# Two GpSimd subtractions swap places in the attention stage of a quantised transformer layer

## What was changed

In the GpSimd program of every slot the low part of the attention output (`o_low`) is now computed after the low parts of the rotated pieces (`rope_low`), where it was computed before them. Nothing is added or removed, and the programs of the other engines stay as they are. The first two slots of the first unit are not touched.

```diff
                         if h == 1:
                             rope_low(0, 0, "Q3")
                     else:
-                        o_low(n - 2)
                         for V, vpar, piece, bank, taken in made_two_before(U, r, h, slots):
                             if piece != "V":
                                 rope_low(V, vpar, piece)
+                        o_low(n - 2)
                     if first and h == 0:
                         start_rope("Q3")
                     else:
```

## The program it belongs to

```python
q = hidden_states @ _dequant(q_codes, q_scales)      # k and v likewise
q = _rope(q)
k = _rope(k)
scores = jnp.einsum('bhqd,bhkd->bhqk', q, k) * scale + mask[None, None]
attn = jax.nn.softmax(scores, axis=-1)
out = jnp.einsum('bhqk,bhkd->bhqd', attn, v)
return out @ _dequant(o_codes, o_scales)
...
x = x + _layernorm(_L0_attn_ref(_layernorm(x, axis=-1), ...), axis=-1)
x = x + _layernorm(_L0_ffn_ref(_layernorm(x, axis=-1), ...), axis=-1)
```

## Baseline

| | us |
|---|---|
| median of 3 runs (lowest to highest) | 1505.2 (1502.62 to 1510.05) |
| the profiled execution | 1510.05 |
| its span | 1508.2 |
| TensorE (PE) busy in the span | 1427.9 |
| VectorE (DVE) busy | 1097.1 |
| ScalarE (ACT) busy | 994.0 |
| GpSimd (POOL) busy | 991.4 |
| TensorE busy between 300 and 1200 us, a stretch of 900 us in the attention stage | 891.30 |

### Its profile

One profiled execution on the slowest core, in us unless ns is written; L12 is line 12 of the kernel. 1 busy time (PEld: TensorE's weight loads), 2 busy tenths in 40 slices (PEclk: granted clock), 3 DMA queues, 4 the chain that ended last, 5 costly groups with the idle time before them and its releaser, 6 DMA issues.

```text
span 1508.2 us, 38106 instructions
## 1 busy us (share of the span) xinstructions
PE 1427.9 (95%) x11104; PEld 855.7 (57%) x11104; DVE 1097.1 (73%) x2469; ACT 994.0 (66%) x2582; POOL 991.4 (66%) x704
## 2 busy tenths in 40 slices
PE   4789799999999999999999999999999968999998
PEld 2455466666665666566666666666666643454543
DVE  7857477787777777677777777777777786686754
ACT  2576677787777787777778777877777753232321
POOL 3477688878878887788788878888888851110100
PEclk9899899999999999999999999999999987999999
DMA  8379898988989888798898989888988854011000
GB/s 273 68 162 175 167 175 176 169 171 171 165 162 172 171 168 163 154 172 168 167 165 162 169 161 171 166 168 171 170 172 174 156 117 79 20 43 42 15 28 28
DMA packets 522589, 216.77 MB, mean 144 GB/s; under 512 B 478944, under 2 KB 480704, under 8 KB 522432
## 3 DMA queue, kind: packets, MB, share of 16 engines
q1 hardware_dynamic: 519968, 210.53, 70.4%
q0 software_dynamic: 2464, 4.23, 1.5%
HBM read 55.32 MB, written 4.19 MB: 39 GB/s over the span
## 4 chain that ended last, share of the span: by engine, by line
PE 76%; DMA 6%; issue 5%; SPq 4%; DVE 4%; POOL 3%; ACT 2%; DVEq 0%; POOLq 0%; ACTq 0%
PE ps_p L813 7%; PE ps_p L815 7%; PE ps_p L814 7%; PE ps_p L837 6%; PE ps_p L838 6%; PE ps_s L1046 4%; PE ps_s L1047 4%; PE ps_s L850 4%; PE ps_s L852 4%; PE ps_s L851 4%; PE ps_o L866 4%; PE ps_o L867 4%; PE ps_o L868 4%; DMA ot<-o_parts 3%; PE ps_p L1060 2%
## 5 line engine op out<-in xcount | busy, mean ns | idle before, releaser
L511 POOL TENSOR_TENSOR p_lo<-prob,p_hi 128x1280 f16<-128x1280 f32 x128 | 336.3, 2628 | 143.2 <-ACT p_hi L659 127.2
L1137 DVE SCALAR_TENSOR_TENSOR y<-ps_p,wo_scale,y 128x512 f32<-128x512 f32 x512 | 381.2, 745 | 56.6 <-PE ps_p L838 54.9
L650 ACT ACTIVATE prob<-prob,exp_bias 128x512 f32<-128x512 f32 (+3 forms) x512 | 285.5, 558 | 12.5
L1150 DVE CUSTOM_DVE_ANT_0 prob<-ps_s,mask 128x512 f32<-128x512 f32 (+3 forms) x512 | 237.4, 483 | 47.1 <-PE ps_s L852 41.2
L813 PE MATMUL ps_p<-x_hi,w_hi 128*128 128x512 f16 x640 | 244.8, 383 | 3.8 <-DVE x_lo L1105 1.4
L814 PE MATMUL ps_p<-x_lo,w_hi 128*128 128x512 f16 x640 | 244.8, 383 | 0.0
L815 PE MATMUL ps_p<-x_hi,w_lo 128*128 128x512 f16 x640 | 244.5, 382 | 0.0
L837 PE MATMUL ps_p<-ot,wo 128*128 128x512 f16 x512 | 199.1, 389 | 35.0 <-DMA ot<-o_parts 30.3
L866 PE MATMUL ps_o<-v_hi,ffn_w 128*128 128x128 f16 x1280 | 222.0, 220 | 0.3 <-ACT o_f L667 0.3
L867 PE MATMUL ps_o<-v_lo,ffn_w 128*128 128x128 f16 x1280 | 222.0, 220 | 0.0
L868 PE MATMUL ps_o<-v_hi,ffn_w 128*128 128x128 f16 x1280 | 221.9, 219 | 0.0
(11 more groups left out here) (102 smaller groups left out, 2948.3 us busy)
## 6 DMA issues: line engine op xcount, KB each, us to landing
swap<-other SPq DMA_DIRECT2D x320, 128.0 KB, 2.6
w_code<-w_codes SPq DMA_DIRECT2D x36, 384.0 KB, 3.3
w_scale<-w_scales SPq DMA_DIRECT2D x36, 384.0 KB, 4.7
o_code<-o_codes SPq DMA_DIRECT2D x35, 256.0 KB, 3.0
swap<-x SPq DMA_DIRECT2D x16, 256.0 KB, 2.7
out<-z SPq DMA_DIRECT2D x16, 256.0 KB, 2.0
ffn_w<-x SPq DMA_DIRECT2D x3, 1024.0 KB, 9.5
ffn_w<-p_hi SPq DMA_TRANSPOSE x128, 3.5
```

What stands on the lines that cost most here:

```text
L511: pool.tensor_tensor(p_lo[:, :], prob[:, hp, :], p_hi[:, :], ALU.subtract).then_inc(p_lod, 1)
L650: act.activation(prob[:, hp, a:a + w], prob[:, hp, a:a + w], ACT.Exp, bias=exp_bias[:, hp, i:i + 1], scale=-1.0, accum_out=exp_sum[:, hp, ...
L1137: dve.scalar_tensor_tensor(tile, ps_p[:, bank, :], scale, tile, ALU.mult, ALU.add).then_inc(o_add, 1)
L1150: dve.tensor_tensor_reduce(prob[:, hp, P_AT[i]:P_AT[i] + w], ps_s[:, bank, col:col + w], mask[:, S - w:], -SCORE_SCALE, NO_MINIMUM, ALU.ad ...
```

## A guess before measuring

TensorE was taken to bound the attention stage. A loss of 5 to 10 us, less some 3 to 5 us given back, made about +3 us, from 1505 to 1508 us, with a range of 1496 to 1524 us.

## Timing with the edit

The kernel now needs 0.57% more time.

| | before | after |
|---|---|---|
| median us (6 runs each; lowest to highest) | 1507.0 (1502.6 to 1510.1) | 1514.4 (1511.2 to 1515.7) |
| span of the profiled execution, us | 1508.2 | 1513.4 |
| TensorE busy, us | 1427.9 | 1423.1 |
| GpSimd busy, us | 991.4 | 1000.6 |

The ratio is 1.0057, with a 95% interval of 1.0037 to 1.0078: the change costs 0.6%, some 7 to 9 us. Four more executions of the changed kernel on record, the profiled one among them, took 1515.3 to 1518.6 us. The profiled execution before was the slowest of its six, so the two spans show less of the difference than the medians.

What follows compares the result with a forecast made beforehand.

Steps and rivals of the forecast that it cites:

- Main cause: Slot 2: two rope_low delay o_low by 2.24 us; only landings of ot after TensorE wants it cost time.
- What is hidden: GpSimd's 1.54 us wait in slot 1 takes up one rope_low; slot 2 starts 1.12 us earlier, ot still in time.
- The loss in the middle: A third of 31 units pay 0.5 us, a few already late ones 1 to 2 us: 5 to 10 us lost.
- The give-back: Earlier rope_add and earlier slot 2 return some 3 to 5 us of TensorE's 7.9 us of stalls for ot.
- The strongest other side: GpSimd runs ahead in every unit, most ot stalls go: 1494 us; faster by over 0.5% had chance 0.2.

## Review

### Why the prediction came out as it did

The prediction was 1508 us, 3 us above before, in a range of 1496 to 1524 us; the time is 1514.4 against 1507.0 us, 7.4 us above. It gave a change within 0.5% the largest chance, 0.46, and a loss of over 0.5%, which came, 0.34. The main cause and the sum of the loss in the middle units were as it said, the sum in part by luck. The term that it subtracted was wrong, and it left out the ends.

**Main cause.** Attention runs in 32 units of four slots, 0 to 3. The low part of the attention output is what the transposing transfer of `ot` waits for, and TensorE's first output tile in the next slot waits for that transfer. In slot 2 of each unit the change puts two GpSimd subtractions of 1.16 us ahead of it. The issue of the transfer moves from 8.47 to 9.28 us after the start of the slot on average, and TensorE stands in slot 3 of 9 of the 28 units traced (units 3 to 30): the stretch of slot 3 sums to 8.7 us, where it was 1.0 us. With the new order in slot 2 alone the kernel took 1523.6 us, 1.19% above before. With the new order everywhere but in slot 2 it took 1508.4 us, 0.18% above. With all of the change but one of the two subtractions back behind, it took 1509.5 us, 0.21% above. So slot 2 makes most of the loss, and there the second subtraction.

**What is hidden, as predicted.** The prediction said that GpSimd's wait in slot 1 takes up one subtraction, so that slot 2 starts about 1.12 us earlier and half of its delay is hidden. In the traces GpSimd's first instruction for slot 2 starts 3.21 instead of 4.12 us behind the slot's start on TensorE (means of units 3 to 30), 0.91 us earlier. It put the landing of `ot` in the unit that it looked at 0.6 us before the use, still in time. In the 18 units where GpSimd is not late and the landing not slow, the transfer is now issued 8.8 us into the slot and `ot` lands 0.5 to 1.3 us before its use, mostly 0.8. Taking this help away is the run with the new order in slot 2 alone, and it doubled the loss. A reordering that cost 1.19% by itself cost 0.57% with this help.

**The loss in the middle: the sum right, in part by luck.** It said that about a third of 31 units would pay 0.5 us, those in which GpSimd's wait in slot 1 is missing, and a few more 1 to 2 us, 5 to 10 us in all. Measured: 9 of 28 units, and 7.7 us more stretch of slot 3 than before. The kernel with the change in the 28 middle units alone was 0.46% slower. But the nine stretches are 0.5 to 1.3 us, 0.95 us on average, and they have two sources. In five of the nine units GpSimd begins slot 2 late, 3.9 to 5.4 us after its start on TensorE instead of 2.7; these are the kind that the prediction meant. In five, one of them also late, the transfer takes 4.1 to 4.8 us to land, where the prediction reckoned with 3.1 us everywhere. One of these, in the rows of GpSimd, SP and TensorE after the change:

```profile
797.25 1.16 POOL L519 TENSOR_TENSOR o_parts<-o_f,o_parts 128x512 f16<-128x512 f32 x1
798.50 1.23 SPq L400 DMA_TRANSPOSE ot<-o_parts  x1
803.35 0.38 PE L837 MATMUL ps_p<-ot,wo 128*128 128x512 f16 x1 [0.86 <-DMA ot<-o_parts]
```

Issued at 798.50 with the usual delay, it would have landed at 801.6 and in time; it landed at 803.2. Such landings are there before the change too, up to 4.9 us, where the larger slack mostly covers them. What makes them long is not shown.

**The give-back, wrong.** It took 3 to 5 us off for GpSimd running ahead, out of the 7.9 us in which TensorE waited for `ot` between 300 and 1200 us. No gain was measured. The new order in slot 1 alone, which has the earlier start of slot 2 without its cost, measured 0.9997 (0.9987 to 1.0007), 2 us less at most; everywhere but in slot 2 it measured 1.0018. The trace before shows why. In units 3 to 30 TensorE waits 8.0 us for `ot`, and 6.6 of them, in six units, at the start of slot 2, for a transfer issued in slot 1. That issue did not wait for `o_low`. The longest of them, in the rows of GpSimd, SP and TensorE before the change:

```profile
599.03 1.16 POOL L519 TENSOR_TENSOR o_parts<-o_f,o_parts 128x512 f16<-128x512 f32 x1
599.55 1.42 SPq L391 DMA_TRANSPOSE ffn_w<-p_lo  x1
601.25 1.27 SPq L400 DMA_TRANSPOSE ot<-o_parts  x1
606.27 0.58 PE L837 MATMUL ps_p<-ot,wo 128*128 128x512 f16 x1 [2.49 <-DMA ot<-o_parts]
```

`o_low` is done at 600.19, but SP, which sends the transfers in the fixed order p_hi, p_lo, o, is at p_lo until 600.97 and issues the one of `ot` only at 601.25; it lands 4.9 us later. In all six units `o_low` was done 0.6 to 1.5 us before the issue, and SP had finished with p_lo 0.3 us before it. An earlier `o_low` could not end these stalls, and after the change there are still six of them, 5.4 us in all.

**The ends, left out.** In the first unit the transfer out of slot 2 had no slack even before: it was issued at 85.81 us, and TensorE, already standing, started the tile at 89.00. The change moved the issue to 87.94 and the tile to 91.10, and TensorE stood 2.1 us longer over the scores and the tile. Behind that stall its granted clock was 0.50, the 1.2 GHz level, from 92 to 96 us, where it was 1.00 before; slot 3 of that unit ended 4.7 us later. With the change in the first two and last two units alone the kernel was 0.29% slower, 4.6 us. In its trace slot 3 of the first unit has the same stall, and from the start of that slot to the start of the fourth unit it takes 104.5 us, where the kernel before takes 102.4 and the whole change 104.3. So about 2 us of the ends' share are seen, all in the first three units; behind the middle units neither trace is longer than that of before. Where the rest arises is not shown: the profiled execution of that kernel took 1506.7 us, 4 us less than its median. Nor is it shown why 0.18% stay with slot 2 in the old order: in that kernel's trace the middle is no longer than in one with the old order in all middle units, so these some 2 us lie at the ends or in differences between executions.

**The strongest other side**, 1494 us by most stalls vanishing, rested on the same give-back and is ruled out by the runs with slot 1 alone and with all but slot 2.

### What to carry to other kernels

Before an instruction moves behind others in an engine's program, work out for each place where it does so how much later its consumer's transfer is issued, and set that beside the slack there: here one more instruction of 1.16 us in one slot of four made most of the difference. Take the slack with the late rounds and the slow landings, as they and not the usual round paid here. An idle wait that gets filled on an engine off the critical path is worth only the stalls downstream that it ends, so look at each of those and see what its transfer waited for before booking it: here the queue was still at work on the transfer ahead. Look at the first and last rounds by themselves, since slack that the middle has may be missing there, and a stall may be followed by a stretch at the lower clock, as in the first unit here.

### What the hardware showed that was not expected

GpSimd was busy 9.2 us longer (1000.6 against 991.4 us) for the same instructions. The `q_lo` subtraction takes 1.16 us, but 1.87 us in slot 0 of all 28 middle units after the change; before, it was `o_low`, in the same place, that was stretched, to 1.5 us on average. After the change, GpSimd and VectorE in one slot 0:

```profile
698.71 2.61 POOL L511 TENSOR_TENSOR p_lo<-prob,p_hi 128x1280 f16<-128x1280 f32 x1 [2.31 <-ACT p_hi L659]
701.28 1.87 POOL L503 TENSOR_TENSOR q_lo<-rot,q_hi 128x512 f16<-128x512 f32 x1
...
699.56 2.58 DVE L1071 SCALAR_TENSOR_TENSOR w_lo<-w_scale,w_hi 128x768 f32 x1
```

VectorE's `w_lo` starts 0.85 us into `p_lo`, which keeps its 2.6 us; `w_lo` ends 0.82 us after it. `q_lo` starts when `p_lo` ends and then takes 0.71 us more than its 1.16. Where `w_lo` started first, in the trace before, it took 0.95 us, and `p_lo` behind it was the one stretched:

```profile
769.79 0.95 DVE L1071 SCALAR_TENSOR_TENSOR w_lo<-w_scale,w_hi 128x768 f32 x1
...
770.16 3.06 POOL L511 TENSOR_TENSOR p_lo<-prob,p_hi 128x1280 f16<-128x1280 f32 x1 [1.86 <-DMA ffn_w<-p_lo]
```

In all 28 middle units after the change `w_lo` ends 0.8 us behind the end of `p_lo`, whether it began 0.25 or 1.07 us into it. So the two take turns: whichever started first goes on undisturbed, and the later one stands. The Trainium skill, SBUF — State Buffer, Who interferes with whom, states that a VectorE instruction with two SBUF inputs contends with a GpSimd one that reads SBUF, and that the order of issue decides which of them blocks. `w_lo` has two such inputs, and the trace agrees. It cost no time that these traces show: in slot 0 `ot` lands some 2.6 us before it is used, by the mean issue and use of units 3 to 30, and slot 1 behind it is not stretched in any of them.
